# Feed-forward pair steps of a vision tower: a passage interleaved with attention, transposes first on TensorE, four factor buffers, and eight extra matmuls in each step

### Which function is being tuned?

```python
def reference(x, cls_tok, ...):          # x: 64 x 224 x 224 x 3
    h = tokenise(x) @ W + b              # shifted patches, 196 tokens of 192 per image
    h = concatenate([cls_tok, h], axis=1)                       # 64 x 197 x 192
    h = h + attn(layernorm(h))           # 12 heads of 64, fake-quantised q, k, v, probabilities, output
    h = h + ffn(layernorm(h))
    return h

def ffn(x):                              # rows of 192, hidden 512
    up, gate = split(bitlinear(x, w_in, g_in), 2, axis=-1)
    return bitlinear(silu(gate) * up, w_out, g_out)

def bitlinear(x, w, g):                  # rmsnorm, per-row 8-bit quantisation, ternary weights
    n = x * rsqrt(mean(x * x) + 1e-6) * g
    s = 127.0 / max(max(abs(n)), 1e-5)
    return (clip(round(n * s), -128, 127) / s) @ weight_quant(w).T
```

### Which lines change?

Four parts. The pair steps 0 to 3 of each engine stand between its last image steps, and waits for all additions give way to waits for the images that a pair needs. On TensorE the two groups of transposes stand ahead of the hidden matmuls. The dequantisation factors go to `ft`, a ring of four, and on VectorE their computation, the aggregation of statistics and the row maximum stand elsewhere in the step. TensorE ends each step from t = 5 on with eight matmuls of the hidden shape into PSUM bank 7, which nothing reads. Cut to its core (the image step of VectorE, otherwise unchanged, moves behind the pair step):

```diff
+        ft = sb("ft", [128, 4, 2, 2], fp32)
...
-            first = (LAGS + 3) // 2 * 2
-            for t in range(first):
-                step(t, t % 2)
+            first = 14
+            for t in range(EARLY, first):
+                step(t, t % 2, t % 4)
...
+        EARLY = 4
+        def wait_added(eng, t):
+
+            last = (256 * (t + 1) - 1) // N if t < 8 else B - 1
+            for p in range(2):
+                wait(eng, s_added[p], 32 * ((last - p) // 2 + 1))
...
 # SyncE
-            for p in range(2):
-                sp.wait_ge(s_added[p], 32 * (B // 2))
-            def pair_step(t, par):
-                if at := pair_of(t)(0):
-                    r, n = at
-                    wait_apart(sp, s_t["zc"], t - 1)
-                    sp.dma_start(tin[0:r, par, 0:n, :], pair_rows(h_att, t, r, n)).then_inc(s_t3[par], 16)
+            def pair_step(t, par, q):
+                pair, oth = pair_of(t), 1 - par
+                if at := pair(-1):
+                    r, n = at
+                    if isinstance(t, int):
+                        wait_added(sp, t + 1)
+                    wait_apart(sp, s_t["zc"], t)
+                    sp.dma_start(tin[0:r, oth, 0:n, :], pair_rows(h_att, t + 1, r, n)).then_inc(s_t3[oth], 16)
+            images(image_step, -2, B + 4)
+            wait_added(sp, 0)
+            sp.dma_start(tin[:, 0, :, :], pair_rows(h_att, 0, 128, 2)).then_inc(s_t3[0], 16)
+            pairs(pair_step, 0, EARLY - 1)
...
 # ScalarE: SiLU's scale; the load of tres waits for its images
-                                       scale=pt[0:r, oth, F_, 0, a:a + 1]).then_inc(s_t["silu"], 1)
+                                       scale=ft[0:r, (q + 2) % 4, 0, a:a + 1]).then_inc(s_t["silu"], 1)
...
+            images(image_step, -2, B + 2)
+            pairs(pair_step, 0, 1)
+            images(image_step, B + 3, B + 3)
+            pairs(pair_step, 2, EARLY - 1)
+            images(image_step, B + 4, B + 4)
...
 # GpSimd
+            images(image_step, -2, B + 1)
+            pairs(pair_step, 0, 1)
+            images(image_step, B + 2, B + 2)
+            pairs(pair_step, 2, EARLY - 1)
+            images(image_step, B + 3, B + 3)
...
 # VectorE: bn_aggr now ahead of the maximum of yg, then
                 factors(0)
                 centre(0)
                 factors(1)
                 centre(1)
                 factors(2)
-                if at := pair(0):
-                    v.tensor_reduce(val(0, par, MAX, r, n), zc[0:r, par, 0:n, :], ...)
+                factors(4)
                 factors(3)
 # y of pair(3)
-                if at := pair(3):
-                    dve.wait_ge(s_t["y"], 2 * (t - 3) + at[1])
-                factors(4)
 # oo of pair(5)
+                if at := pair(0):
+                    v.tensor_reduce(val(0, par, MAX, r, n), zc[0:r, par, 0:n, :], ...)
...
+                if b == B + 1:
+                    pairs(pair_step, 0, 0)
                 if has_unit(b, -2 * U1):
                     normalise(b - 2, par, (tri + 1) % 3, 0)
...
+            images(image_step, -2, B + 2)
+            pairs(pair_step, 1, 2)
+            images(image_step, B + 3, B + 3)
+            pairs(pair_step, 3, EARLY - 1)
...
 # TensorE: pair(2) and pair(5) transposes now stand ahead of pair(3)'s hidden matmuls
+                if (pair(5) or pair(3)) and (not isinstance(t, int) or t > EARLY):
+                    for _ in range(8):
+                        mm(psum[:, 7, :], zT3[:, oth, 0, 0, :], winb[:, 0, 0:HID], start=True, stop=True)
...
+            images(image_step, -2, B + 2)
+            pairs(pair_step, 0, 1)
+            images(image_step, B + 3, B + 3)
+            pairs(pair_step, 2, EARLY - 1)
+            images(image_step, B + 4, B + 4)
+            pe.wait_ge(evac["y"], B)
```

More of the change, by code:

```diff
@@ L284, in vit_tower_kernel @@
         ORD = [0, 2, 1, 3]
-        def images():
-            return [(-1, 1), (0, 0)], [(B - 1, (B - 1) % 2), (B, B % 2)]
         U1 = 6
@@ L324, in vit_tower_kernel @@
         wdeq4 = sb("wdeq4", [128, 2, 2], fp32)
-        MS, RMS, MAX, T_, A127, INV, S_, F_ = range(8)
+        ft = sb("ft", [128, 4, 2, 2], fp32)
+        MS, RMS, MAX, T_, A127, INV, S_ = range(7)
         def val(which, par, k, rows, n=None):
@@ L346, in over_pairs @@
                 for j in range(UNROLL):
-                    step(UNROLL * i + first + j, j % 2)
+                    step(UNROLL * i + first + j, j % 2, (first + j) % 4)
             for t in range(first + whole, NPAIR + LAGS):
-                step(t, t % 2)
+                step(t, t % 2, t % 4)
         def pair_rows(dram, j, rows, n):
@@ L357, in loads_of, with images, pairs @@
             return 16 * ((j - par) // 2 + 1) if isinstance(j, int) else 8 * (j - par) + 16
-        def over_images(eng, step):
-            for b in range(-2, B + 5):
-                step(b, b % 2, b % 3)
+        EARLY = 4
+        def images(image_step, first, last):
+            for b in range(first, last + 1):
+                image_step(b, b % 2, b % 3)
+        def pairs(pair_step, first, last):
+            for t in range(first, last + 1):
+                pair_step(t, t % 2, t % 4)
+        def wait_added(eng, t):
+            last = (256 * (t + 1) - 1) // N if t < 8 else B - 1
+            for p in range(2):
+                wait(eng, s_added[p], 32 * ((last - p) // 2 + 1))
         def dst_rows(dram, y, x, half, along_x):
@@ L467, in _ @@
                 load_xT(image)
-            over_images(sp, image_step)
-            for p in range(2):
-                sp.wait_ge(s_added[p], 32 * (B // 2))
-            def pair_step(t, par):
-                if at := pair_of(t)(0):
-                    r, n = at
-                    wait_apart(sp, s_t["zc"], t - 1)
-                    sp.dma_start(tin[0:r, par, 0:n, :], pair_rows(h_att, t, r, n)).then_inc(s_t3[par], 16)
+            def pair_step(t, par, q):
+                pair, oth = pair_of(t), 1 - par
+                if at := pair(-1):
+                    r, n = at
+                    if isinstance(t, int):
[6 more added lines that the diff above has]
+            pairs(pair_step, 0, EARLY - 1)
             over_pairs(sp, pair_step)
@@ L577, in _, with pair_step @@
             act.wait_ge(s_stage_free, 4)
-            over_images(act, image_step)
-            def pair_step(t, par):
+            def pair_step(t, par, q):
                 pair, oth = pair_of(t), 1 - par
@@ L641, in pair_step @@
                     r, n = at
+                    if isinstance(t, int):
+                        wait_added(act, t - 4)
                     act.dma_start(tres[0:r, par, 0:n, :], pair_rows(h_att, t - 4, r, n)).then_inc(s_t3b[par], 16)
@@ L645, in pair_step @@
                     act.dma_start(pair_rows(out, t - 6, r, n), oo[0:r, par, 0:n, :]).then_inc(s_t3o[par], 16)
-            for p in range(2):
-                act.wait_ge(s_added[p], 32 * (B // 2))
+            images(image_step, -2, B + 2)
[3 more added lines that the diff above has]
+            images(image_step, B + 4, B + 4)
             over_pairs(act, pair_step)
@@ L708, in image_step, with pair_step @@
                                        att[0:r, par, t, :], accum_op=ALU.add).then_inc(s_added[par], 16)
-            over_images(pool, image_step)
-            def pair_step(t, par):
+            def pair_step(t, par, q):
                 pair, oth, g = pair_of(t), 1 - par, nc.gpsimd
@@ L900, in _, with pair_step, factors, centre @@
             dve.wait_ge(s_wq, 4)
+            for k in range(2):
+                v.tensor_copy(wdeq4[:, k, :], wdeq[:, k:k + 1].to_broadcast([128, 2])).then_inc(s_wdeq4, 1)
+            dve.wait_ge(s_wdeq4, 2)
+            def pair_step(t, par, q):
+                pair, oth = pair_of(t), 1 - par
+                V = lambda k: pt[:, oth, k, :, :]
+                step = s_t["step"]
+                def factors(phase):
+                    x, y = pair(1), pair(4)
+                    if not x and not y:
+                        return
+                    if phase == 0:
+                        if x:
+                            dve.wait_ge(s_t["x_rms"], t)
+                            dve.wait_ge(s_t["amax"], t)
+                        if y:
+                            dve.wait_ge(s_t["y_rms"], t - 3)
+                            dve.wait_ge(s_t["y_amax"], t - 3)
+                        v.tensor_tensor(V(T_), V(RMS), V(MAX), ALU.mult).then_inc(step, 1)
+                    elif phase == 1:
+                        dve.wait_ge(step, 3 * t - 2)
+                        v.tensor_scalar(V(A127), V(T_), Q_EPS, 1.0 / 127.0, ALU.max, ALU.mult).then_inc(step, 1)
+                    elif phase == 2:
+                        dve.wait_ge(step, 3 * t - 1)
+                        v.reciprocal(V(INV), V(A127)).then_inc(step, 1)
+                    elif phase == 3:
+                        dve.wait_ge(step, 3 * t)
+                        v.tensor_tensor(V(S_), V(INV), V(RMS), ALU.mult).then_inc(s_t["factors"], 1)
```

(99 more changed lines are left out.)

### What did one profiled run look like?

The page is one execution under the profiler, slowest core; times in us unless marked ns, Lnnn a source line. Parts: engine busy times, 40 slices in busy tenths (PEclk is TensorE's granted clock), DMA queues, the critical chain, the costliest instruction groups (busy, mean ns, idle before and its releaser), DMA issues.

```text
span 1277.7 us, 31970 instructions
## 1 busy us (share of the span) xinstructions
PE 1098.7 (86%) x10782; PEld 678.1 (53%) x10782; DVE 1086.9 (85%) x1979; ACT 933.1 (73%) x1877; POOL 462.4 (36%) x540
## 2 busy tenths in 40 slices
PE   7999995799999999999999999996367577777776
PEld 6999995245555555555555555554233344444443
DVE  6666777189999999999999999999479989899886
ACT  0000000699999999999999999995178888888886
POOL 5544434002211222211112221112256666666664
PEclk9999998699999999999999999998566867777776
DMA  8999994136655655555555665555212322223222
GB/s 284 313 282 294 292 308 161 44 129 161 160 144 142 141 147 159 159 145 141 145 147 160 152 146 142 148 147 143 52 53 82 93 82 84 86 82 90 86 75 73
DMA packets 158358, 187.63 MB, mean 147 GB/s; under 512 B 42864, under 2 KB 119744, under 8 KB 158016
## 3 DMA queue, kind: packets, MB, share of 16 engines
q1 hardware_dynamic: 90656, 138.99, 34.3%
q10 hardware_dynamic: 52224, 37.37, 9.5%
q0 software_dynamic: 15360, 9.70, 8.0%
HBM read 143.06 MB, written 36.12 MB: 140 GB/s over the span
## 4 chain that ended last, share of the span: by engine, by line
PE 71%; ACT 9%; issue 7%; DVE 6%; DMA 3%; POOL 2%; ACTq 1%; SPq 0%; DVEq 0%; POOLq 0%
PE psum L1066 13%; PE psum L1131 12%; PE psum L1194 11%; PE psum L1164 7%; PE psum L1134 7%; PE psum L1227 6%; PE psum L1147 6%; PE psum L1181 5%; ACT yi L608 2%; ACT big L601 2%; ACT ysq L628 2%; DVE big L1041 1%; PE psum L1248 1%; ACT zi L616 1%; PE psum L1082 1%
## 5 line engine op out<-in xcount | busy, mean ns | idle before, releaser
L917 DVE TENSOR_TENSOR pi<-big 128x2364 int16<-128x2364 f32 (+1 forms) x128 | 333.2, 2603 | 11.4 <-DMA big<-z_row 11.3
L707 POOL DMA_DIRECT2D h_res<-att x128 | 135.3, 1153 | 563.7 <-ACT att L545 554.5
L569 ACT ACTIVATE big<-psum 128x788 f32<-128x788 f32 (+1 forms) x384 | 330.3, 862 | 0.4 <-DVE pi L917 0.3
L531 ACT ACTIVATE qki<-psum 128x394 int16<-128x394 f32 x384 | 172.5, 509 | 17.4 <-PE psum L1134 5.6
L1066 PE MATMUL psum<-big 128*128 128x192 f32 (+1 forms) x1128 | 182.5, 326 | 1.5 <-DMA big<-xt 1.5
L1066 PEld LDWEIGHTS psum<-big 128*128 128x128 f32 (+1 forms) x1128 | 180.6, 188 | 2.6 <-issue 1.8
L1227 PE MATMUL psum<-winb,zT 96*128 96x512 bf16 (+1 forms) x396 | 146.9, 538 | 31.1 <-DVE big L1041 30.2
L1194 PE MATMUL psum<-big,sa_hot 128*32 128x197 f32 (+1 forms) x3072 | 168.9, 337 | 0.6 <-DVE zt L941 0.6
L531 ACT ACT_TABLE_LOAD x1 | 1.3, 1283 | 226.6 <-PE psum L1134 226.6
L741 POOL TENSOR_TENSOR big<-big,goutb 128x512 f32<-128x512 f32 (+1 forms) x99 | 123.8, 1271 | 80.3 <-DVE big L1041 80.3
L1131 PE MATMUL psum<-xT,w1b 128*128 128x394 bf16 x384 | 108.3, 342 | 25.2 <-DMA xT<-x_int 16.2
(11 more groups left out here) (105 smaller groups left out, 1826.2 us busy)
## 6 DMA issues: line engine op xcount, KB each, us to landing
big<-z_row SPq DMA_DIRECT2D x192, 394.0 KB, 5.0
big<-xt SPq DMA_DIRECT2D x98, 384.0 KB, 4.6
tin<-h_res SPq DMA_DIRECT2D x49, 192.0 KB, 2.4
tres<-h_res ACTq DMA_DIRECT2D x49, 192.0 KB, 2.5
out<-oo ACTq DMA_DIRECT2D x49, 192.0 KB, 2.6
h_res<-big ACTq DMA_DIRECT2D x78, 96.0 KB, 4.4
h_res<-att POOLq DMA_DIRECT2D x64, 96.0 KB, 3.1
x_int<-big ACTq DMA_DIRECT2D x93, 64.0 KB, 4.2
```

What stands on the lines that cost most here:

```text
L531: act.activation(qki[:, k, :, :], psum[:, bank, 0:2 * N] .rearrange("p (c n) -> p c n", c=2), ACT.Copy, scale=factor[(F_Q, F_K)[b % 2]])\
L569: act.activation(ex[0:r, tri, t, 4 * g:4 * g + 4, :].rearrange("p (a h) n -> p a h n", a=2), psum[0:r, 2 * t:2 * t + 2, 0:2 * N] .rearrang ...
L707: pool.dma_start(h_res[bass.ds(b - 4, 1), t0:t0 + r, :].rearrange("a n d -> (a n) d"), att[0:r, par, t, :], accum_op=ALU.add).then_inc(s_a ...
L917: v.tensor_tensor(pi[0:r, t, :, 0:N], ex[0:r, it, t, :, :], zb[0:r, ip, :, :], ALU.mult).then_inc(s_pi, 1)
```

### What were the times without the change?

| | before |
|---|---|
| time, median of 3 runs | 1281.3 us (1279.3 to 1283.15) |
| the profiled execution: time, span | 1279.7 us, 1277.7 us |
| TensorE matmul busy | 1098.7 us (86%) |
| VectorE busy | 1086.9 us (85%) |
| ScalarE busy | 933.1 us (73%) |
| GpSimd busy | 462.4 us (36%) |
| mean granted TensorE clock | 0.893 of full speed |
| chain that ended last: PE, ACT, issue, DVE | 71%, 9%, 7%, 6% |

### What happened to the run time?

Faster: a run takes 2.4% less time than it did.

| | before | after |
|---|---|---|
| time, median | 1280.36 us (1279.3 to 1283.15) | 1249.12 us (1247.92 to 1252.4) |
| ratio to before | 1 | 0.9757, 95% interval 0.9732 to 0.9782 |
| span of the profiled execution | 1277.7 us | 1247.5 us |
| mean granted clock | 0.893 | 0.964 |
| first y of the feed-forward starts | 931.95 us | 913.75 us |

The account below looks back on a forecast made before the run. It took a ring of waits to bound the old pair step and ScalarE the new one: 1281.3 less 17 (pair steps) less 15 (passage) is 1249, with part of VectorE's reordering 1247 us, range 1228 to 1264.

Parts of the forecast that it names:

- the ring of waits: Pair steps before: y, hidden matmuls, transposes, two copies, SiLU, y wait in a circle, 6.83 us a step, no engine full.
- transposes first takes the hidden matmuls out of the ring: Pair steps: with transposes ahead, hidden matmuls leave the circle of waits; a step falls to 6.45 to 6.5 us.
- the 17 us of the pair steps: Pair steps: 0.35 us saved a step over 50 steps, 17 us in all.
- had the extra matmuls only hold the clock: Pair steps: eight extra matmuls fill TensorE's idle and should hold the clock near full, off the path.
- ScalarE bounds the new step: Pair steps after: ScalarE's 5.96 us of work sets a step of 6.45 to 6.5 us.
- a gap of 0.45 us for the DMA issues: ScalarE in the pair step: the gap at its store issue, before the copy, stays at 0.45 us.
- the extra set takes half of 3.60 us: TensorE in pair steps: eight extra matmuls take about half of 3.60 us at full clock; TensorE some 5.5 of 6.45 us.
- 15 us on the passage: Attention to feed-forward: steps 0 to 3 run in idle of the last images; fifth step some 15 us earlier.
- 0.35 us a step: Pair steps: the saving from 6.83 us to 6.45 to 6.5 us, counted over 50 steps.
- 2 us for VectorE's new order: VectorE in pair steps: part of its reordering may add, taking the forecast from 1249 to 1247 us.
- the sum: Whole kernel: 1281.3 less 17 for pair steps less 15 for the passage is 1249 us.

### Why was the prediction right?

The 31 us have two causes of about the same size. The first is the passage from attention to the feed-forward: pair steps 0 to 3 run between attention's last images. With them put back behind all image steps, and all else as changed, the kernel took 1261.5 us, ratio 0.9874 against 0.9757, 15 us more, good to about 5; with everything as changed but the new order on TensorE and the extra matmuls, it was 11.5 us faster than before (ratio 0.9910). So the passage is worth 11 to 15 us by the ratios; a profiled execution with the interleaving undone was 8.4 us longer. The second is the pair step, 6.88 to 6.56 us on the average: the new order and the extra matmuls together gave 16 us with the passage undone (ratio 0.9874) and 20 us on top of it (0.9910 to 0.9757). It takes both. With the new order but no extra matmuls the ratio was 0.9919, with the extra matmuls at the end of the step in the old order 0.9890, with neither 0.9910: each alone is within 3 us of neither, which is the noise.

Point by point:

- The prediction said that hidden matmuls, transposes, two copies, SiLU and y form the ring of waits that sets the old step, 6.83 us. What is shown: ScalarE's first copy waited 25.9 us for the transposes in 35 of the steps from 940 to 1240 us, and with neither new order nor extra matmuls the step stayed at 6.86 us, though VectorE had become 0.5 us lighter in it. The ring as a whole is read from such waits and was not cut at each place.
- It said that transposes first takes the hidden matmuls out of the ring, gave the 17 us of the pair steps to that, and had the extra matmuls only hold the clock. As a step by itself this failed. Without the extra matmuls the copy no longer waited for transposes, but TensorE ran at a mean clock of 0.80; at half the clock the hidden set took 3.62 us and SiLU waited for it (11.4 us over 300, 1.02 us in the step shown), and the step stayed at 6.83 us. The order pays only with the clock up.
- It said that ScalarE bounds the new step, its 5.96 us of work and a gap of 0.45 us for the DMA issues. The gap was 0.42 us in the step shown, 25.2 us over 44 steps. With one of the two issues moved to SyncE the mean step went from 6.56 to 6.07 us and the kernel to 1228.9 us. That the issues count at all is because they stand in the stream of the busiest engine. The Trainium skill, "DMA: Bandwidth & Descriptors", section "Rules for kernel authors", says that spreading DMAs over engines "only saves sequencer issue time"; this case agrees, and that time, 0.39 us an issue, was worth 19 us by the ratios (0.9757 and 0.9611).
- It said that the extra set takes half of 3.60 us at the full clock and holds the clock near full, with TensorE off the path. Measured 1.89 us, clock 0.99 over the pair steps, TensorE busy 79% of them. With the extra set at the same place in the old order the mean clock was 0.96 and it fell in every fourth step for a while, so it is not the extra work alone that holds it.
- It put 15 us on the passage, for the fifth step: the fifth y came 17.5 us earlier, 15.2 us without the 2.3 us of scatter between the two executions. Of the 15.9 us at the first y, 11.6 go with the interleaving; 3.1 us stayed when that was undone and belong to the other parts of the change.
- It put 0.35 us a step, 17 us, on the pair steps: measured 0.32 us, 13.5 us over the 42 steps between the 7th y and the 49th, and 2.2 us lost behind the last y. In the unrolled loop the steps go 6.3, 6.6, 6.4 and 6.8 us in turn; three of 7.4 to 7.8 us raise the mean.
- It added 2 us for VectorE's new order. That step missed: with old order and no extra matmuls the 0.55 us saved on one instruction left the step at 6.86 against 6.88 us, since VectorE did not bound it. That 1247 us came so near to 1249.1 us is in part luck. In the traces the spans differ by 30.2 us: 2.3 us by which that execution happened to be ahead in attention, 15.9 us up to the first y, 0.7 us over the next six steps, 13.5 us over the 42 behind them, less 2.2 us behind the last y. The first and the last of these were in no term of the sum, and they cancel.

What decides whether the clock holds is the least certain part. At the end of the old order TensorE's idle is one stretch of 1.45 us or more in most steps; behind some of 1.85 us and more the clock fell to half, the extra set then took 3.44 us, ScalarE waited 1.80 us, and that step took 7.64 us. Transposes first cuts the idle into 0.79 and 0.49 us in the step shown, and the clock stayed full from 1012 to 1200 us. The old order with the extra set put between transposes and output matmuls also has two short idles, 0.56 and 0.71 us, clock 0.98, steps of 6.57 us, and took 1254.2 us, 10 us less by the ratios than with the set at the end (0.9815 and 0.9890, intervals apart). So with the order unchanged the place of the extra set, and with it of the idle, is worth 10 us; the 5 to 7 us that are left to the changed kernel are only partly seen (its first y is 3.4 us earlier). That the split idle is what holds the clock fits these traces, and no run varied the idle alone.

### What carries over to other kernels?

Extra matmuls that keep the clock up can land on the path when the clock falls all the same: here a set of 1.89 us became 3.44 us, and 6.4 us steps became 7.6 us. Where they stood mattered as much as that they were there: look at the longest idle stretch of a step, and not only at its sum. Before that, ask which engine bounds the step once TensorE is quick, and take from that engine's stream all that another can issue: one DMA issue moved from ScalarE to SyncE was worth 19 us here, as much as the new order and the extra matmuls together. And look at where one stage drains before the next begins: work of the next stage put between its last images was worth some 8 to 15 us here.

### What did the hardware show?

With the old order and the extra set at the end of the step, TensorE was busy 78% of 1100 to 1200 us, and the granted clock fell from 1.00 to 0.50 there behind single idles of 1.85 and 1.86 us. In the changed kernel, with 0.79 and 0.49 us and 80% busy, it stayed at 1.00; that kernel's one fall in the middle of the pair steps, at about 1008 us, came behind an idle of 2.10 us. The length of an idle does not settle it alone: idles of 1.86 us at 1050.0 and 1076.1 us and one of 2.10 us at 970.2 us passed without a fall in the first of these kernels, and with the extra set between transposes and output matmuls the clock fell twice behind pieces of 1 us or less. The Trainium skill, "TensorE: Matmul & The Clock Gate", section "What's actually happening", says that half the clock is the default and that "activity releases the throttle"; the traces agree: 0.75 in the pair steps before, 1.00 with the extra work.

ScalarE's stream goes on to a DMA issue while an activation still runs: the issue at 1108.81 lies within the activation that began at 1108.63. So the first of two issues is hidden and the second is not, 0.42 us of gap with two and none with one.

A VectorE instruction on 128x4 values took 676 ns (median) where GpSimd's multiply of 128x512 ran beside it, and 130 ns in its new place ahead of that. The kernel before shows both: in its four instances that began with no such multiply running, the instruction took 150 to 160 ns. Where they meet, it ends 0.03 us after the multiply does:

```profile
1132.34 1.27 POOL L741 TENSOR_TENSOR big<-big,goutb 128x512 f32<-128x512 f32 x1 [1.25 <-DVE big L1041]
...
1132.96 0.68 DVE L990 TENSOR_TENSOR pt<-pt,wdeq 128x4 f32<-128x4 f32 x1
```
